# One of two VectorE scans moved ahead of the ratio, and both taken a duo earlier

## The diff under test

Before, quotient(n) began with both scans of line n+2, which so came behind ratio(n-1) and ahead of t1(n). Now quotient(n) scans line n+3: the scan to the ends between t2(n) and ratio(n), with the waits that stood before the two, and the scan from the heads behind ratio(n). The operands of the scans are the same.

```diff
@@ -932,7 +932,7 @@
                                                 root.unsqueeze(2).to_broadcast([128, GROUPS, GC]))
                 ins.then_inc(scale_ready, 1)
 
-            def sum_windows(n):
+            def sum_to_ends(n):
 
                 k = nth_summed(n)
                 dve.wait_ge(squares_ready, k + 1)
@@ -940,9 +940,12 @@
                     dve.wait_ge(bands_ready, 3)
                 if k >= SUM_RING:
                     dve.wait_ge(of_20_ready, k - SUM_RING + 1)
-                end, head = ends[k % SUM_RING], heads[k % SUM_RING]
-                nc.vector.tensor_tensor_scan(end[:, 0:LINE][:, ::-1], restart, squares_ps[:, 0:LINE][:, ::-1], 0.0,
-                                             ALU.mult, ALU.add)
+                nc.vector.tensor_tensor_scan(ends[k % SUM_RING][:, 0:LINE][:, ::-1], restart, squares_ps[:, 0:LINE][:, ::-1],
+                                             0.0, ALU.mult, ALU.add)
+
+            def sum_from_heads(n):
+
+                head = heads[nth_summed(n) % SUM_RING]
                 nc.vector.tensor_tensor_scan(head[:, 0:REACH], squares_ps[:, C_WIN - 1:C_WIN - 1 + REACH],
                                              restart[:, 0:REACH], 0.0, ALU.add, ALU.mult).then_inc(scanned, 1)
 
@@ -973,8 +976,6 @@
             def quotient(n, arrived, behind_t1=None, before_ratio=None):
 
 
-                if summed(n + 2):
-                    sum_windows(n + 2)
                 dve.wait_ge(q_ready, n + 1)
                 if ratio_prev(n) is not None:
                     wait_kept(ratio_prev(n))
@@ -990,9 +991,13 @@
                     before_ratio()
                 for j, g in arrived[:1]:
                     measure(1, j, g)
+                if summed(n + 3):
+                    sum_to_ends(n + 3)
                 dve.wait_ge(t1_ready, n + 1)
                 dve.wait_ge(t2_ready, n + 1)
                 nc.vector.scalar_tensor_tensor(t1, t1, 2.0, in_bank(N), ALU.add, ALU.mult).then_inc(ratio_ready, 1)
+                if summed(n + 3):
+                    sum_from_heads(n + 3)
                 for j, g in arrived[1:]:
                     measure(1, j, g)
 
```

## The program it belongs to

```python
g = groupnorm(x)                      # 32 groups of 6 channels, per batch
s = box_sum(g, axis=2, w=5)           # along the width, zero-padded
num = box_sum(s * s, axis=3, w=20)    # along the channels
d = box_sum(box_sum(g * g, axis=2, w=5), axis=3, w=20)
norm = c1[None, :]                    # how many of the 5 columns exist
out = x + nan_to_num(num / (d * norm), nan=1.0)
```

## Where the time went without the edit

| what | value |
|---|---|
| median of 3 runs | 362.52 us (362.28 to 362.77) |
| the profiled execution's own time | 362.92 us |
| its span in the profile | 360.5 us |
| PE (TensorE matmul) busy | 344.9 us, 96% |
| DVE (VectorE) busy | 316.6 us, 88% |
| ACT (ScalarE) busy | 271.3 us, 75% |
| POOL (GpSimd) busy | 269.7 us, 75% |
| chain that ended last, by engine | PE 76%, ACT 5%, DVE 2% |

### Profiler output for the unedited kernel

The page is one execution under the profiler, slowest core; times in us unless marked ns, Lnnn a source line. Parts: engine busy times, 40 slices in busy tenths (PEclk is TensorE's granted clock), DMA queues, the critical chain, the costliest instruction groups (busy, mean ns, idle before and its releaser), DMA issues.

```text
span 360.5 us, 7730 instructions
## 1 busy us (share of the span) xinstructions
PE 344.9 (96%) x2810; PEld 334.1 (93%) x2810; DVE 316.6 (88%) x663; ACT 271.3 (75%) x407; POOL 269.7 (75%) x217
## 2 busy tenths in 40 slices
PE   3999989999999999999999999999999999999992
PEld 3999979999999999999998999999999999999992
DVE  1999985666899999899997999999999999999985
ACT  1555548989899999988966777777787777777762
POOL 5000037687888888888858899999999999999953
PEclk9999999999999999999999999999999999999998
DMA  8999500279888996222222054777677676777648
GB/s 240 327 328 327 179 2 0 90 225 279 278 283 274 283 283 201 90 87 89 87 89 68 22 133 88 176 175 165 163 164 168 154 159 153 155 163 169 163 119 262
DMA packets 70581, 61.84 MB, mean 172 GB/s; under 512 B 1424, under 2 KB 66960, under 8 KB 70544
## 3 DMA queue, kind: packets, MB, share of 16 engines
q1 hardware_dynamic: 66240, 50.14, 44.8%
q0 software_dynamic: 4032, 11.01, 17.2%
q10 hardware_dynamic: 272, 0.20, 0.2%
HBM read 25.17 MB, written 25.17 MB: 140 GB/s over the span
## 4 chain that ended last, share of the span: by engine, by line
PE 76%; ACT 5%; DVE 2%; issue 1%; POOL 1%; POOLq 0%; DVEq 0%; ACTq 0%
PE N L701 24%; PE U L692 17%; PE S L692 13%; PE D L701 12%; PE D L757 5%; PE S L701 5%; ACT xs L606 2%; ACT xc L570 1%; ACT q L624 1%; ACT u L587 1%; POOL xs L478 1%; DVE ratio L858 0%; POOLq L102 0%; ACT b_r L658 0%; DVE xs L1006 0%
## 5 line engine op out<-in xcount | busy, mean ns | idle before, releaser
L692 PE MATMUL S<-b,xs 128*128 128x128 f32 x564 | 72.2, 279 | 5.8 <-DMA xs<-x 5.8
L486 POOL TENSOR_TENSOR xs<-xs,ratio 128x768 f32<-128x768 f32 x32 | 58.4, 1824 | 25.7 <-DVE ratio L995 25.7
L692 PEld LDWEIGHTS S<-b,xs 128*128 128x128 f32 x564 | 68.2, 194 | 6.1 <-issue 5.7
L470 POOL TENSOR_TENSOR xs<-xs,mean_c 128x768 f32<-128x768 f32 x31 | 64.7, 2086 | 0.0
L987 DVE SCALAR_TENSOR_TENSOR N<-N,q 128x768 f32<-128x768 f32 x62 | 59.4, 958 | 2.8 <-PE N L701 2.2
L470 POOL TENSOR_TENSOR xc<-xs,mean_c 128x768 f32<-128x768 f32 x31 | 56.8, 1832 | 2.2 <-PE U L692 2.2
L624 ACT ACTIVATE q<-D 128x768 f32<-128x768 f32 x48 | 38.9, 810 | 24.0 <-PE D L757 13.7
L630 ACT ACTIVATE q<-q 128x768 f32<-128x768 f32 x62 | 52.3, 844 | 2.0
L701 PE MATMUL N<-b_r,xs 128*128 128x138 f32 (+2 forms) x384 | 52.4, 285 | 0.3 <-DVE ratio L995 0.2
L701 PE MATMUL N<-b,xs 128*128 128x138 f32 x372 | 50.0, 283 | 0.0
L701 PEld LDWEIGHTS N<-b_r,xs 128*128 128x128 f32 x384 | 48.4, 190 | 0.9 <-issue 0.7
(11 more groups left out here) (119 smaller groups left out, 658.9 us busy)
## 6 DMA issues: line engine op xcount, KB each, us to landing
out<-xs SPq DMA_DIRECT2D x30, 768.0 KB, 5.0
xs<-x SPq DMA_DIRECT2D x18, 768.0 KB, 5.4
xs<-x SPq DMA_DIRECT2D x7, 1536.0 KB, 15.0
xs<-xs POOLq DMA_DIRECT2D x28, 384.0 KB, 4.1
out<-xs SPq DMA_DIRECT2D x2, 384.0 KB, 4.8
out<-xs SPq DMA_DIRECT2D x3, 192.0 KB, 3.7
out<-xs ACTq DMA_DIRECT2D x1, 192.0 KB, 3.4
```

The source lines that it names most:

```text
L470: nc.gpsimd.tensor_tensor(pairs(xc_of(n)), pairs(x_flat(n)), mean, ALU.subtract)\
L486: nc.gpsimd.tensor_tensor(x_flat(n), x_flat(n), ratio_of(n), ALU.add)\
L692: mm = nc.tensor.matmul(bank[:, i, chunk], rows[:, at:at + 128], weights[:, :], start=True, stop=True)
```

## Timing with the edit

The edit cost 0.8% of the run time.

| | before | after |
|---|---|---|
| median | 362.40 us (6 runs) | 365.56 us (365.21 to 365.81, 6 runs) |
| ratio, 95% interval | | 1.008 (1.0065 to 1.0095) |
| span in the profile | 360.5 us | 362.9 us |

The kernel became 3.2 us slower. A reading of the diff goes ahead of the traces: the second scan did not move. Before, quotient(n+1) began with both scans of line (n+1)+2; now quotient(n) ends with the second scan of line n+3. That is the same line at the same place of VectorE's order, behind ratio(n), though the program now counts it to the duo before. The whole change is that ratio and the first scan, the one to the ends, changed places.

The account below looks back on a forecast made before the run. TensorE was taken to bound the kernel where the change acts; 0.2 us of stall per two duos, 0.1 us per duo over 30 duos, adds 3.0 us. Forecast 365.5 us, range 363.6 to 367.0.

Parts of the forecast that it names:

- TensorE bounds this stretch before the change: Batch 1: TensorE busy all 20.00 us at full granted clock, VectorE 18.91 us; one duo takes 4.82 us.
- ratio would start 0.71 us later: In a duo, after t2: ratio moves from 266.35 to about 267.06 and ends at about 268.01.
- the scan would not wait for ScalarE's squares: Between t2 and ratio: squares are written by 265.59, before t2 ends at 266.24, so the scan starts about there.
- the 0.57 us of slack would be used up first and 0.2 us be left: Ahead of the next duo's sum_n: it starts at 268.06 to 268.11 instead of 267.87, leaving 0.2 us of stall.
- The 0.05 to 0.1 us set aside for the semaphore: Between ratio's end and sum_n's start: an estimated 0.05 to 0.1 us for the semaphore.
- this is paid once in two duos: Stalled sum_n(n+1) delays only duo n+2's D sum: half of 0.2 us lost per duo, 3.0 us over 30 duos.
- the earlier sums gain nothing: Second scan, behind ratio, still ends before the next q; the earlier sums bring no gain, since nothing waited for them.
- The strongest way to the other side: D chain has more slack; gap and 0.57 us swallow the move, time stays 362.6 us; within 0.2% given 0.14.

## Looking back

### Why the prediction was right

The main cause: VectorE's scan now stands between t2 (N times q, written in place into N's bank) and ratio (the operation that reads t2 there), so ratio ends 0.7 us later. N has one bank, and TensorE may not begin the next duo's N sums before ratio has read it. TensorE's order had 0.57 us of slack there; the rest, with 0.11 us for the semaphore, became a stall of 0.21 us in two duos. That is 0.10 us per duo (a block of 128 x 768), 3.05 us over 30 duos in the traces and 3.16 us in the medians (362.40 to 365.56 us). It is shown by a run that keeps the scan ahead of ratio and the late ratio, but lets ratio read another bank so that TensorE's N sums wait for t2 alone: 362.40 us against 362.55 before.

Point by point:

- That TensorE bounds this stretch before the change: confirmed. VectorE is busy 18.91 of 20 us there and 17.84 after, so it is not what became too slow, and without the wait for ratio TensorE's 4.82 us per duo came back. VectorE's wait for q in batch 1 rose from 5.1 to 13.9 us, but most of that is time that its own operations, now closer together, no longer take up: with half a scan ahead the wait rose too, to 9.7 us, and the kernel lost nothing.
- That ratio would start 0.71 us later: measured by its distance from t2's start, 1.06 us before and 1.76 after, 0.70 us.
- That the scan would not wait for ScalarE's squares: confirmed. It starts 0.86 us behind t2's start, the pitch of work back to back. With half the scan ahead of ratio and the same wait for the squares the kernel took 362.34 us, ratio to the kernel before 0.9997.
- That the 0.57 us of slack would be used up first and 0.2 us be left: confirmed on both sides. Half a scan ahead costs nothing (ratio then ends 0.31 us before the weight load); the whole scan makes two duos 9.85 us long, where they were 9.64, 0.21 us of stall. The 0.05 to 0.1 us set aside for the semaphore rested on no row of the trace before; from ratio's end to the weight load the changed kernel took 0.11 to 0.12 us. Ratio itself became 0.02 us shorter (0.93 for 0.95 us), which took back part of that. So the mechanism and the size of the loss were foreseen, but that 365.5 us came within 0.1 us of the measured time is partly luck.
- That this is paid once in two duos: confirmed. The argument was that ratio of one duo holds up the N sums of the next, those hold up the D sum of the duo behind it, and from that D sum its ratio descends, so the loop closes over two duos. Two duos of the changed kernel, 4.89 and 4.96 us in turn, are longer by the one stall of 0.21 us. With a scan and a half ahead, ratio came another 0.46 us later and two duos became 0.46 us longer (372.14 us, not the 380 us that a payment in each duo would have given). With both scans ahead (381.26 us in one execution) a loop of one duo takes over, N sums, t2, scans, ratio, 5.43 us. In the change itself that loop is far off: without one scan's 0.87 us it would take an estimated 4.56 us, less than the 4.82 us of TensorE's own work. Why the two duos of the loop are not equally long is left open.
- That the earlier sums gain nothing: nothing waited for them. More plainly than the prediction saw it, only the first scan comes earlier at all; the second stands where it stood, behind ratio of the same duo.
- The strongest way to the other side, that the D chain had slack beyond this and would swallow the delay, did not come about: in both traces ScalarE's root begins 0.03 to 0.04 us behind the end of the D sum, and t1 0.03 us behind the end of q, so nothing in the chain could start earlier.

### What to carry to other kernels

On a saturated engine, ask of every wait in its order how much slack it has, and where the delayed work comes back into that order: a delay below the slack is free (0.3 us here, with half a scan moved), one above it is paid as often as its loop closes, here once in two duos. Work put between the last reader of a single buffer and the work ahead of it lengthens the time that the buffer is held, though nothing is added to any engine. And a run that hits its number may do so by another loop: look at the periods of the duos, not at the time alone.

### What the runs showed of the hardware

- TensorE's matmul busy time does not show stalls of this size: 20.00 of 20.00 us before and after, while the period of a duo went from 4.82 to 4.925 us. The weight loads' busy time hardly does: 113.35 to 112.85 us of 120. The spacing of one recurring weight load shows them.
- After a stall the profile shows the first matmul of N 0.03 us behind its weight load (269.13 to 269.16 in the changed kernel), without one 0.11 us (267.87 to 267.98 in the kernel before), and the twelve then span 1.68 us, not 1.61.
- An operation of VectorE with one input in PSUM and one in SBUF took 0.95 us; with both in SBUF it took 1.74 to 1.90 us on average while GpSimd worked on SBUF, and with t2 written to SBUF the kernel became 14 us slower (376.76 us in the old order of scans).
- A scan of 400 elements holds VectorE's next operation back by 0.89 us, one of 200 by 0.48 us. An estimate from these two: about 0.41 us for 200 elements, and some 0.07 us for the instruction.
